# A gated layer in seven block products, exps of 1024 columns, and one block of value products in each attention batch

## The edit

- The gated layer is computed in seven block products: of the hidden rows (two halves), of the inner dimension (two halves) and of the tokens (two blocks of 512). A filler is now one product for w1 (bank 6) and for w2 (bank 7), four matmuls of 512 columns each. For 128 units that makes 224 fillers of eight matmuls, where there were 256. The products are added up in SBUF by VectorE: `take` reads each product out of its bank, and `finish` makes gated units of four of every seven sums. GpSimd forms the sums of the weights (`weight_sums`), VectorE those of the values (`gated_sum`).
- The batches hold up to four tiles in two slots of up to 1024 columns: 252 batches in place of 272. One exp covers a slot. The bias factor of each key is no longer added in the exp but multiplied into the values and the column of ones when the values are evicted, by VectorE in place of ScalarE. Two slots of two banks take the place of a ring of four banks.
- In each batch both slots' value products come together, behind the eight filler matmuls.
- The fillers in the 252 batches are 224 gated ones, six empty ones and 22 of Wo; ten of Wo run behind the last batch. Loads, stores and buffers are placed anew for this.

```diff
-BATCHES = [[(qc, P, k) for k in range(kt, min(kt + 2, NKT))]
-           for qc in range(4) for P in PAIR_ORDER for kt in range(PK0[P], NKT, 2)]
...
+def tiles(P):
+    return [(kt, s) for kt in range(PK0[P], NKT) for s in (0, 1) if kt >= KT0[2 * P + s]]
+
+
+BATCHES = []
+for _g, (_qc, _P) in enumerate(GROUPS):
+    _t = tiles(_P)
+    for _i in range(0, len(_t), 4):
+        BATCHES.append((_g, [_t[_i + _k:_i + min(_k + 2, 4)] for _k in (0, 2) if _i + _k < len(_t)]))
...
+NG, NIDLE, NWO = 224, 6, 22
+FILL = [("gated", f // 7, f % 7) for f in range(NG)] + [("none", 0, 0)] * NIDLE + [("wo", k, 0) for k in range(NWO)]
+assert len(FILL) == NB
+RES = {1: (0, 0), 4: (0, 1), 5: (1, 1), 6: (1, 0)}
+DONE_OF = [(f // 7, f % 7) for f in range(NG) if f % 7 in RES]
...
-    eT = [sb(f"eT{i}", [128, 512], BF16, DYN_AT + 1024 * i if i < 6 else 47104 + 1024 * (i - 6)) for i in range(8)]
...
+    eT = [sb(f"eT{i}", [128, 1024], BF16, DYN_AT + 2048 * i) for i in range(4)]
...
+        def gated(f, w, lo, hi):
+            _, n, i = FILL[f]
+            j, T = n // 2, n % 2
             if lo == 0:
-                if F_PREV[f] is not None:
-                    e.wait_ge(s_fd, F_PREV[f] + 1)
-                elif F_BANKS[f] > 5:
-                    q_evicted(Q_LAST[F_BANKS[f]])
-                if kind == "w1" and k % 2 == 0:
-                    e.wait_ge(l_w12[k // 2 % NW12], 16 * (k // 2 // NW12 + 1))
-                if kind == "wo" and k % 8 == 0:
-                    e.wait_ge(l_wo, 16)
+                if f:
+                    e.wait_ge(s_b[w], f)
+                else:
+                    q_evicted(Q_LAST[6 + w])
+                if i == 0 and T == 0:
+                    e.wait_ge(l_w[2 * j % 4], 16 * (2 * j // 4 + 1))
+                elif 2 <= i < 6 and T == 0:
+                    e.wait_ge(s_ws, 4 * j + {2: 2, 3: 2, 4: 4, 5: 3}[i])
+                if i in (2, 3, 5, 6) and j == 0:
+                    e.wait_ge(s_gt, 4 * T + {2: 2, 3: 3, 5: 3, 6: 4}[i])
+            weight = (gate_weight(j, 0, 1), gate_weight(j, 0, 0), XW[1], XW[0], XW[2], gate_weight(j, 1, 0),
+                      gate_weight(j, 1, 1))[i][:, w, :, :]
+            value = (own_quarter(T, 1, 0), own_quarter(T, 0, 0), TS[T]["t2"], own_quarter(T, 0, 1),
+                     own_quarter(T, 1, 1), TS[T]["t3"], TS[T]["t4"])[i]
+            for c in range(lo, hi):
+                t = e.matmul(BK[6 + w], weight[:, c, :], value[:, c, :], start=(c == 0 and i in (0, 1, 5)), stop=(c == 3),
+                             skip_group_check=True)
+            if hi == 4:
+                t.then_inc(s_f[w], 1)
...
-        def values(qc, P, kt):
-            n, g = N0[qc, P, kt], GROUP[qc, P]
-            for k, s in enumerate(sides(P, kt)):
+                t.then_inc(s_fw, 1)
+
+        def fill_before(b, h):
+            if FILL[b][0] == "gated":
+                gated(b, 0, 2 * h, 2 * h + 2)
+            elif FILL[b][0] == "wo":
+                project(FILL[b][1], 2 * h, 2 * h + 2)
...
+        def scores(b):
+            g, slots = BATCHES[b]
+            qc, P = GROUPS[g]
+            if OPENS[b]:
+                q_evicted(g)
+            for u, slot in enumerate(slots, U0[b]):
+                m = M_OF[u]
+                if m >= 2:
+                    e.wait_ge(s_exp, m - 1)
+                elif m == 1:
+                    q_evicted(Q_LAST[3])
+                for k, (kt, s) in enumerate(slot):
+                    ko = KOFF[P] + (kt - PK0[P]) * 128
+                    t = e.matmul(PS2[m % 2][:, 512 * k:512 * k + 512], K[64 * s:64 * s + 64, ko:ko + 128],
+                                 Q[64 * s:64 * s + 64, qc, P, :], start=True, stop=True, tile_position=(64 * s, 0))
+                t.then_inc(s_qk, 1)
+
+        def values(b, k):
+            g, slots = BATCHES[b]
+            qc, P = GROUPS[g]
+            if k >= len(slots):
+                return
+            u = U0[b] + k
+            e.wait_ge(s_exp, M_OF[u] + 1)
+            for c, (kt, s) in enumerate(slots[k]):
                 first = kt == KT0[2 * P + s]
-                e.wait_ge(s_exp, M_OF[n + k] + 1)
                 if first and g:
                     e.wait_ge((s_ca, s_cb)[s], g)
                 elif first:
-                    q_evicted(Q_LAST[3 + s])
+                    q_evicted(Q_LAST[4 + s])
                 vo = VOFF[kt] + (P - P0[kt]) * 130 + 65 * s
                 for qb in range(4):
-
-                    t = e.matmul(side_bank(s)[:, qb, :], eT[(n + k) % 8][:, 128 * qb:128 * qb + 128], V[:, vo:vo + 65],
-                                 start=(first and qb == 0), stop=(kt == NKT - 1), skip_group_check=True)
-                t.then_inc(s_av, 1)
+                    t = e.matmul(side_bank(s)[:, qb, :], eT[u % 4][:, 512 * c + 128 * qb:512 * c + 128 * qb + 128],
+                                 V[:, vo:vo + 65], start=(first and qb == 0), stop=(kt == NKT - 1), skip_group_check=True)
+            t.then_inc(s_av, 1)
 
...
         for b in range(NB + 1):
-            prev = BATCHES[b - 1] if b else []
             if b < NB:
-                for ev in BATCHES[b]:
-                    scores(*ev)
+                scores(b)
             if b:
-                fill(b - 1, 4, 8)
-            if prev:
-                values(*prev[0])
+                fill_behind(b - 1)
             if b < NB:
-                fill(b, 0, 2)
-            if len(prev) == 2:
-                values(*prev[1])
+                fill_before(b, 0)
             if b - 1 in G_DONE:
                 transposed(G_DONE[b - 1])
             if b < NB:
-                fill(b, 2, 4)
-        fill(NB, 0, 8)
-        fill(NB + 1, 0, 8)
+                fill_before(b, 1)
+            if b:
+                values(b - 1, 0)
+                values(b - 1, 1)
+        for k in range(NWO, 24):
...
         for b in range(NB + 1):
             if b < NB:
-                for qc, P, kt in BATCHES[b]:
-                    n = N0[qc, P, kt]
-                    for k, s in enumerate(sides(P, kt)):
-                        h = 2 * P + s
-
-                        e.wait_ge(s_qk, n + k + 1)
-                        e.activation(eT[(n + k) % 8][:, :], BK[RING[M_OF[n + k] % 4]], AF.Exp,
-                                     bias=p2[:, h * 32 + kt:h * 32 + kt + 1], scale=0.125).then_inc(s_exp, 1)
+                for u, slot in enumerate(BATCHES[b][1], U0[b]):
+                    w = 512 * len(slot)
+                    e.wait_ge(s_qk, u + 1)
+                    e.activation(eT[u % 4][:, 0:w], PS2[M_OF[u] % 2][:, 0:w], AF.Exp, scale=0.125).then_inc(s_exp, 1)
             if b - 1 in G_DONE:
                 context(G_DONE[b - 1])
-            if b:
+            if b - 1 in R_OF:
                 gate(b - 1)
...
+        def evict_values(n):
+            _, kt, pa, pb = UNITS[n]
+            vo, m = VOFF[kt] + (pa - P0[kt]) * 130, 2 * (pb - pa)
+            e.wait_ge(s_u, n + 1)
+            e.tensor_tensor(V[:, vo:vo + m * 65].rearrange("p (m c) -> p m c", c=65)[:, :, 0:64],
+                            BK[unit_bank(n)][:, 0:m * 64].rearrange("p (m r) -> p m r", r=64),
+                            factors[:, 2 * pa:2 * pb, kt].unsqueeze(2).to_broadcast([128, m, 64]), ALU.mult
+                            ).then_inc(s_uv, 1)
...
+        def gated_sum(T, k):
+            x11, x12, x21, x22 = [own_quarter(T, i, t) for i, t in ((0, 0), (0, 1), (1, 0), (1, 1))]
+            ts = TS[T]
+            if k:
+                e.wait_ge(s_gt, 4 * T + min(k, 2))
+            if k == 0:
+                e.tensor_tensor(ts["t3"][:, :, :], x22, x12, ALU.subtract).then_inc(s_gt, 1)
+            elif k == 1:
+                e.tensor_tensor(ts["t2"][:, :, :], ts["t3"][:, :, :], x11, ALU.add).then_inc(s_gt, 1)
+            elif k == 2:
+                e.tensor_tensor(x12, x12, x11, ALU.subtract).then_inc(s_gt, 1)
             else:
-                fo, a = k % 8, ac_of(k)
-                e.wait_ge(s_f, f + 1)
-                if AC_CNT[k] > 1:
-                    e.wait_ge(l_ac[a], 16 * (AC_CNT[k] - 1))
-                e.tensor_scalar(AC[a][:, :], bank, cv[:, 152 + fo:153 + fo], None, ALU.add).then_inc(s_fd, 1)
-
-        e.wait_ge(s_q, 32)
-        for b in range(NB + 1):
-            tanh_behind = b and FILL[b - 1][0] == "w1"
-            if b and not tanh_behind:
-                finish_fill(b - 1)
-            if b in G_DONE:
-                normalised(G_DONE[b])
-            if tanh_behind:
-                finish_fill(b - 1)
+                e.tensor_tensor(ts["t4"][:, :, :], x21, ts["t2"][:, :, :], ALU.subtract).then_inc(s_gt, 1)
+
+        def take(f, w):
+            _, n, i = FILL[f]
+            bank = BK[6 + w]
+            e.wait_ge(s_f[w], f + 1)
+            if i in (0, 2, 3, 4):
+                if f >= 7:
+                    e.wait_ge((s_tm, s_ho)[w], R_TO[f - 2])
+                elif i == 3:
+                    e.wait_ge((s_tm, s_ho)[w], 1)
```

(218 more changed lines are left out.)

258 lines of the change are left out of this document (104 added, 154 removed).

## The computation

```python
xn = _layernorm(x)                                   # x: (4, 4096, 1024)
# attention, 16 heads of 64:
q, k, v = xn @ Wq + bq, xn @ Wk + bk, xn @ Wv + bv
scores = einsum('bhqd,bhkd->bhqk', q, k) / 8 + slope[h] * (k_pos - q_pos)
attn = softmax(scores) @ v @ Wo + bo
# feed-forward, ternary weights (values -1, 0, 1), one scale per output row:
h = silu(xn @ w1.T * s1) * (xn @ w2.T * s2)          # 1024 -> 4096, the gated layer
h = gelu(h @ h1.T * s)                               # 4096 -> 4096
h = gelu(h @ h2.T * s)                               # 4096 -> 4096
ffn = h @ w3.T * s                                   # 4096 -> 1024
return x + attn + ffn
```

## The kernel as it stood

| | before |
|---|---|
| median of 3 runs | 2831.51 us (2830.39 to 3284.91) |
| profiled execution, its own time | 2833.63 us |
| its span (slowest core) | 2832.1 us |
| PE busy | 2770.2 us (98%) |
| DVE busy | 1443.9 us (51%) |
| ACT busy | 1293.5 us (46%) |
| POOL busy | 337.9 us (12%) |
| mean granted TensorE clock of that core | 0.997 |
| chain that ended last, PE's share | 91% |
| of it at L521 (three later layers) | 62% |
| of it at L422 (gated layer and projections) | 16% |
| of it at L437 and L453 (scores and values) | 5% and 4% |

### One profiled run, no edit

The page is one execution under the profiler, slowest core; times in us unless marked ns, Lnnn a source line. Parts: engine busy times, 40 slices in busy tenths (PEclk is TensorE's granted clock), DMA queues, the critical chain, the costliest instruction groups (busy, mean ns, idle before and its releaser), DMA issues.

```text
span 2832.1 us, 58900 instructions; the slowest of 8 cores (2813.0 to 2832.1 us)
## 1 busy us (share of the span) xinstructions
PE 2770.2 (98%) x20516; PEld 1655.0 (58%) x20516; DVE 1443.9 (51%) x2666; ACT 1293.5 (46%) x2312; POOL 337.9 (12%) x555
## 2 busy tenths in 40 slices
PE   6999999999999999999999999999999999999999
PEld 3544444444444446666666666666666666666666
DVE  5422222222232355666666666566666766666664
ACT  3538888878888842333333223233332233333331
POOL 2310001001001011111111011111110011111101
PEclk9999999999999999999999999999999999999999
DMA  8597898996644587777777877777778877777765
GB/s 187 135 162 103 98 104 104 99 97 84 90 74 71 98 156 135 131 131 123 132 131 126 232 147 128 124 133 131 121 132 211 162 134 133 123 134 133 124 138 107
DMA packets 133164, 362.53 MB, mean 128 GB/s; under 512 B 30800, under 2 KB 53456, under 8 KB 132304
## 3 DMA queue, kind: packets, MB, share of 16 engines
q0 software_dynamic: 77184, 262.18, 61.0%
q1 hardware_dynamic: 53392, 85.42, 12.8%
q10 hardware_dynamic: 2304, 11.17, 1.2%
HBM read 564.24 MB, written 56.62 MB: 219 GB/s over the span
## 4 chain that ended last, share of the span: by engine, by line
PE 91%; DMA 4%; ACT 2%; issue 2%; DVE 1%; POOL 0%; another core or an unknown queue 0%; DVEq 0%; ACTq 0%; POOLq 0%; SPq 0%
PE PS L521 62%; PE PS L422 16%; PE PS L437 5%; PE PS L453 4%; PE PS L400 2%; DMA out<-AC 1%; PE PS L381 1%; PE PS L371 1%; PE PS L419 1%; ACT eT L591 1%; DMA xin<-xk 1%; DMA Wk<-Wk 1%; DMA W<-h_d 1%; ACT Q L580 0%; DVE AC L741 0%
## 5 line engine op out<-in xcount | busy, mean ns | idle before, releaser
L610 ACT ACTIVATE ROW<-ROW,cv 128x342 f32<-128x342 f32 (+1 forms) x384 | 223.4, 582 | 954.4 <-DVE ROW L813 954.3
L591 ACT ACTIVATE eT<-PS,p 128x512 bf16<-128x512 f32 x972 | 594.2, 698 | 104.7 <-PE PS L437 100.0
L422 PE MATMUL PS<-XN,W 128*128 128x512 bf16 x2048 | 564.0, 381 | 5.7 <-DVE TH L727 2.8
L521 PE MATMUL PS<-Bh,W 128*128 128x342 bf16 (+1 forms) x2688 | 402.9, 308 | 0.0
L521 PE MATMUL PS<-Ah,W 128*128 128x342 bf16 (+1 forms) x2496 | 374.2, 308 | 0.0
L521 PEld LDWEIGHTS PS<-Bh,W 128*128 128x128 bf16 x2688 | 261.3, 97 | 132.0 <-issue 0.2
L521 PEld LDWEIGHTS PS<-Ah,W 128*128 128x128 bf16 x2496 | 242.7, 97 | 122.5
L727 DVE SCALAR_TENSOR_TENSOR TH<-TH,PS 128x512 f32<-128x512 f32 x128 | 87.8, 686 | 392.6 <-ACT TH L571 379.4
L521 PE MATMUL PS<-Bt,X 128*128 128x342 bf16 (+1 forms) x1792 | 281.7, 309 | 2.9 <-DVE X L799 2.9
L521 PE MATMUL PS<-Bt,W 128*128 128x342 bf16 (+1 forms) x1792 | 280.2, 308 | 0.0
L453 PEld LDWEIGHTS PS<-V,eT 128*128 128x128 bf16 x3888 | 190.6, 98 | 131.3 <-issue 7.8
(11 more groups left out here) (89 smaller groups left out, 2479.4 us busy)
## 6 DMA issues: line engine op xcount, KB each, us to landing
W<-h2sl POOLq DMA_DIRECT2D x192, 512.0 KB, 6.8
W<-h1sl POOLq DMA_DIRECT2D x156, 512.0 KB, 6.8
W<-w POOLq DMA_DIRECT2D x64, 512.0 KB, 10.6
W<-w_d SPq DMA_DIRECT2D x48, 512.0 KB, 6.0
xin<-xk SPq DMA_DIRECT2D x32, 512.0 KB, 7.3
W<-h_d SPq DMA_DIRECT2D x24, 512.0 KB, 7.2
w_d<-w3sl POOLq DMA_DIRECT2D x8, 1024.0 KB, 20.6
out<-AC POOLq DMA_DIRECT2D x32, 256.0 KB, 5.4
```

What stands on the lines that cost most here:

```text
L422: t = e.matmul(bank, W12[j % NW12][:, 0 if kind == "w1" else 1, i, :], own(i, tc), start=(i == 0), stop=(i == 7))
L521: m = e.matmul(bank[:, 0:n], W[r][:, c, :], ops[PRODUCTS[r]][:, c, 0:n], start=(c == 0), stop=(c == 15))
L591: e.activation(eT[(n + k) % 8][:, :], BK[RING[M_OF[n + k] % 4]], AF.Exp, bias=p2[:, h * 32 + kt:h * 32 + kt + 1], scale=0.125).then_inc(s_ ...
L610: e.activation(R_[:, 0:n], R_[:, 0:n], AF.Gelu, bias=0.0, scale=cv[:, c0:c0 + 1]).then_inc(s_ac, 1)
```

## Timing with the edit

Run time went up by 0.98%.

The changed kernel took 2857.98 us (median of 10 runs) beside 2833.56 us for the kernel before on the same chip. The ratio is 1.0098, with a 95% interval of 1.0082 to 1.0115: slower by 1%, about 28 us. (The ratio compares only executions in the chip's faster state; the medians, 24 us apart, include slower ones.) The profiled execution itself took 2871.64 us, above the median. The page is that of its slowest core, 7, whose clock was 0.989. For comparisons I read core 3, at 0.992, in both traces (2832.1 us before, 2847.7 us after).

What follows compares the result with a forecast made beforehand. The prediction took TensorE to bound the attention stage: 56 us saved by fewer matmuls, minus 53 for grouped value products, plus 30 for fewer switches and batches, minus 5 for bunching, some 28 us gained; 2803 us, range 2755 to 2845.

Steps and rivals of the forecast that it cites:

- The saving of the matmuls: On TensorE in the attention stage, 256 of 2048 filler matmuls fewer save about 56 us, all on the path.
- The value products in one block: On TensorE in each batch, sixteen value products together show 0.72 us of weight loads instead of 0.50, costing 53 us.
- fewer switches and batches: On TensorE, one change between matmul kinds less per batch and 20 batches fewer give back some 30 us, an estimate.
- The bunching of VectorE's work: In the attention stage, VectorE's some 530 us of work fits on average in about 740; 5 us charged for bunching.
- The rival that came true: In the attention stage, VectorE sets the pace, adding 0.3 us to each of 252 batches: about 2875 us; no separate chance.

## Afterwards

### Why the prediction was wrong

The main cause: TensorE waits for VectorE to empty the filler's bank, 77 us on core 3, where such waits were 4 us before. VectorE does its work in order, and the eviction that frees the bank stands behind other work, some of it held up by GpSimd. Idle time in the attention stage rose by 62 us, and stretches at the lower clock behind the longest waits cost some 15 us more. Together they ate the saving of 57 us and 20 us beyond it on that core. With the two finishing products of VectorE, which turn the sums into gated values, cut to 8 of 512 columns the kernel ran at 0.9897 of the time before, in place of 1.0098.

**The saving of the matmuls: right.** The prediction took 56 us for 256 matmuls of 512 columns fewer, at 0.87 us for four. In the run with one eviction moved ahead, whose clock stayed at 1.00, TensorE's busy time in the stage was 752.5 us against 809.6 us before, 57 us less.

**The value products in one block: wrong.** The prediction charged 53 us, because 16 weight loads in a row would show 0.72 us in place of 0.50, and gave back 30 us for fewer switches and batches. Sixteen loads took 0.74 us in the changed kernel's timeline, not 0.97, and a full batch without a wait took 2.86 us from scores to scores (median on core 3), with one block and with two, and in the kernel before. The net charge of 23 us should have been about zero. The block does cost something, but through VectorE: with the value products put back into two blocks the changed kernel was 14 us faster, at 35 us of waits behind evictions in place of 77.

**The bunching of VectorE's work: this step failed.** The prediction held 530 us of VectorE's work against 740 us, said that it fits on average, and charged 5 us. The 530 us were nearly right (557 measured), but the waits came to 77 us, because the products of w1 have one bank and no second one, and the average does not show that. From the end of a w2 product VectorE does: eviction 0.69, finishing product 0.68, a pause of 0.26 between two dependent products, finishing product 0.75, eviction 0.69. That is 3.07 us. TensorE wants the bank of w1 back after one batch, 2.86 us. With two value blocks it wants it 0.25 us later, at 3.11 us, and with that order the waits ahead of all fillers but the first of each seven fell from 49 to 10.5 us. The sum of 3.07 us is short by 0.21 us; the shortest common wait was 0.36 us, and the other 0.15 us are not explained. Every division of attention outputs (1.0 us) comes on top. Four of seven batches have finishing products, not three as the prediction had it. Putting the eviction ahead of the finishing products in two of seven batches, with no work taken away, gave 24 us; cutting the evictions to 8 of 512 columns, with the finishing products whole, brought the kernel to 0.9908 of the time before, as much as cutting the finishing products did. So it is the sum of the work in one queue.

**What the prediction did not see: GpSimd.** The added weight sums (2.12 us each, four for every 14 batches) stopped VectorE's finishing product, which now reads two operands from SBUF: 2.24 us at the longest in place of 0.68, and 13 times on core 3 more than 1.5 us for one of the two products. Evictions, which read a PSUM bank, kept their 0.69 us in the same stretches. The Trainium skill (SBUF — State Buffer, section Who interferes with whom) says that a VectorE instruction with two SBUF inputs contends with a GpSimd instruction that reads SBUF, and that one with at most one SBUF input, outside the two-port modes, does not. The trace agrees in both halves, with these numbers. In the kernel before the same products read PSUM (0.686 and 0.750 us each). Cutting the sums from 1024 to 64 columns gave 23 us, part of it through the clock. It is for the most part the same stall that the reordering hides: with both the stage took 816.6 us in the mean of eight cores, with either alone 817.0 and 819.9, and 853.7 in the changed kernel.

**The clock.** The prediction had none of it. The busy time of TensorE with the same matmuls was 767.5 us in the changed kernel and 752.5 us with the eviction moved: 15 us, at a granted clock of 0.98 and 1.00. Stretches at 1.2 GHz in place of 2.4 sum to 34 us in the one and 7 us in the other.

**The rival that came true.** The prediction named this way in words, VectorE setting the pace at 0.3 us for each batch, and gave 2875 us. Measured were 77 us in 224 gated fillers, 0.34 us in the mean, and 2858 us. The mechanism is the one it named, but that the size fits so well is partly luck: the waits were 97, of 0.8 us in the mean, and not a little in each batch; the 2875 us held 23 us for the block, which cost nothing, and nothing for GpSimd or the clock. It deserved to be the main case: 2.8 us of work in a period of 2.9 left no room, and the pause of 0.26 us was not counted.

What stays open: how much the smaller ring of store buffers costs. VectorE waited 7.6 us for stores on core 3, with waits of TensorE of 4.5 and 2.6 us behind them, and no run isolated that. The changed kernel was measured on one chip only and the kernels derived from it on two others, so their gains on it rest on ratios to the kernel before.

### What to carry to other kernels

Where an engine empties a bank that has one buffer, add up all that it does in order from the moment it is released to the moment the bank is wanted again, with the pauses between dependent instructions, and hold the sum against one period, not the busy time against the stage. Put what frees the busiest engine's buffer ahead of what only finishes results; that gained 24 us here with no work taken away. Before handing sums to GpSimd, look at which VectorE instructions read two operands from SBUF at that time.

### What the runs showed of the hardware

- A VectorE product of two SBUF operands that starts while GpSimd adds waits for the end of that addition, whatever its own size: 512 columns took 2.24 us in place of 0.68, ending 0.55 us behind GpSimd, and 8 columns up to 1.91 us in place of 0.16. In two cases the product had started 0.08 us before the addition; it took 0.68 us as always, the addition took 2.58 us in place of 2.12, and the next product of VectorE waited.
- Weight loads of the value products come closer together in a long block than in a short one: 8 took 0.50 us and 16 took 0.74 us, so the further eight added 0.24 us.
- An exp of 1024 columns took 1.02 us. One of 512 took 0.70 us in the kernel before, where it also added a bias, and 0.59 us in the changed one. ScalarE's busy time in the stage fell from 682 to 575 us, but TensorE had waited for exps only 2.0 us before (2.6 us after), so there was nothing to gain.
- Of eight waits of TensorE of about 2.0 us behind VectorE's held-up product, six were followed by 3.4 us at 1.2 GHz and two were not; with the value products in two blocks it was three of seven. The stage's granted clock was 0.98 with them; with GpSimd's sums cut it was 0.99, and with the eviction moved ahead 1.00.
